# Two transformer layers over 16 samples: TensorE's second feed-forward product of one sample moved ahead of the first product of the next

**Trace summary.** The page is one execution under the profiler, slowest core; times in us unless marked ns, Lnnn a source line. Parts: engine busy times, 40 slices in busy tenths (PEclk is TensorE's granted clock), DMA queues, the critical chain, the costliest instruction groups (busy, mean ns, idle before and its releaser), DMA issues.

```text
span 1319.7 us, 25516 instructions
## 1 busy us (share of the span) xinstructions
PE 1198.9 (91%) x7780; PEld 990.0 (75%) x7780; DVE 997.0 (76%) x2940; ACT 942.3 (71%) x2309; POOL 501.9 (38%) x669
## 2 busy tenths in 40 slices
PE   4999878999999999999488999999868998999997
PEld 2899867888888888888357778888666666778886
DVE  4788756767776767667689999999857887577675
ACT  1356336888888888888257889888838988456665
POOL 1355513332332323333544331232255651245555
PEclk7899979999999999999689999999969999889999
DMA  8000003212212222122100000000000000000000
GB/s 293 4 9 10 10 3 143 45 45 42 41 39 43 45 41 44 40 47 53 32 13 14 17 13 1 4 9 8 9 20 18 18 14 1 1 13 19 20 19 26
DMA packets 42615, 42.45 MB, mean 32 GB/s; under 512 B 4320, under 2 KB 41440, under 8 KB 42096
## 3 DMA queue, kind: packets, MB, share of 16 engines
q1 hardware_dynamic: 42480, 40.82, 12.3%
HBM read 38.48 MB, written 2.33 MB: 31 GB/s over the span
## 4 chain that ended last, share of the span: by engine, by line
PE 64%; DVE 12%; issue 12%; POOL 6%; ACT 5%; DMA 1%; POOLq 0%; DVEq 0%; ACTq 0%
PE bank L260 13%; PE bank L261 12%; PE bank L262 12%; PE bank L1255 4%; PE bank L1634 4%; PE bank L1188 2%; POOL w_b L641 2%; DVE w_d L1772 2%; PE bank L1200 2%; PE bank L1211 2%; PE bank L332 2%; PE bank L1265 1%; ACT w_a L1654 1%; DVE st L287 1%; DVE xn L324 1%
## 5 line engine op out<-in xcount | busy, mean ns | idle before, releaser
L1042 DVE TENSOR_TENSOR lo_b<-w_ab,hi_b 128x512 fp32r<-128x512 f32 x256 | 206.2, 808 | 117.1 <-ACT hi_b L917 115.2
L916 ACT ACTIVATE w_ab<-bank,pb 128x512 f32<-128x512 f32 x256 | 176.5, 689 | 48.3 <-PE bank L262 31.0
L1078 POOL TENSOR_TENSOR summed_b<-summed_b,w_b 128x512 f32<-128x512 f32 x56 | 97.4, 1740 | 215.9 <-DVE w_b L1035 215.9
L917 ACT ACTIVATE hi_b<-bank,pb 128x512 fp32r<-128x512 f32 x256 | 174.9, 683 | 0.0
L308 POOL TENSOR_TENSOR ve<-mv,epsilons 128x2 f32<-128x2 f32 x128 | 28.9, 226 | 270.1 <-DVE mv L291 269.8
L260 PE MATMUL bank<-xp_hi,w_hi 128*128 128x512 f32 x256 | 117.6, 459 | 0.0
L1989 POOL TENSOR_TENSOR w_a<-w_a 128x512 f32<-128x512 f32 x64 | 83.0, 1296 | 87.8 <-ACT w_a L1728 87.4
L260 PE MATMUL bank<-hi_b,w_hi 128*128 128x512 f32 x256 | 101.9, 398 | 0.7 <-DVE lo_b L1042 0.7
L261 PE MATMUL bank<-xp_lo,w_hi 128*128 128x512 f32 x256 | 101.6, 397 | 0.0
L262 PE MATMUL bank<-xp_hi,w_lo 128*128 128x512 f32 x256 | 101.3, 396 | 0.0
L261 PE MATMUL bank<-lo_b,w_hi 128*128 128x512 f32 x256 | 100.8, 394 | 0.0
(11 more groups left out here) (275 smaller groups left out, 3537.4 us busy)
## 6 DMA issues: line engine op xcount, KB each, us to landing
G_b<-gates SPq DMA_DIRECT2D x128, 128.0 KB, 4.0
pw<-in_pw SPq DMA_DIRECT2D x1, 4096.0 KB, 14.1
gate<-modrow SPq DMA_DIRECT2D x64, 64.0 KB, 2.9
modb<-modrow SPq DMA_DIRECT2D x32, 128.0 KB, 2.9
X<-in_x SPq DMA_DIRECT2D x4, 512.0 KB, 10.9
out<-X SPq DMA_DIRECT2D x8, 256.0 KB, 2.9
pd<-in_pd SPq DMA_DIRECT2D x1, 1993.0 KB, 10.1
pa<-in_pa SPq DMA_DIRECT2D x1, 1921.5 KB, 10.3
```

The costliest lines, as they stand in the source:

```text
L916: nc.scalar.activation(r_b[:, g % 3, :], h_banks[g % 3][:, :], ACT.Relu, bias=bias)
L917: nc.scalar.activation(hi_b[:, c % 4, :], h_banks[g % 3][:, :], ACT.Relu, bias=bias)\
L1042: nc.vector.tensor_tensor(out=lo_b[:, c % 4, :], in0=r_b[:, (m * CHUNKS + c) % 3, :], in1=hi_b[:, c % 4, :].bitcast(fp32), op=ALU.subtract)\
L1078: nc.gpsimd.tensor_tensor(out=summed_b[m % 2], in0=src, in1=gated_b[:, e % 2, :], op=ALU.add).then_inc(SBP["s"], 1)
```

**Starting point.**

- time, median of 3 (lowest to highest): 1317.11 us (1313.64 to 1318.54)
- the profiled execution: its own time, its span: 1321.44 us, 1319.7 us
- busy over the span: PE, VectorE, ScalarE: 91%, 76%, 71%
- 697 to 835 us: PE, VectorE, ScalarE busy; granted clock: 131.29, 127.86, 114.99 us; 1.00
- 835 to 935 us: the same: 98.22, 91.93, 86.42 us; 1.00
- 935 to 990 us: the same: 38.78, 36.00, 29.69 us; 0.81
- 700 to 980 us: VectorE's `z2` addition (L1406) waits for PE L1255: 14.9 us in 28 waits, the longest 4.1 us
- 700 to 980 us: PE's first product (L260) waits for ScalarE's `v` copy (L1300): 1.2 us in 8 waits

**Reference program.**

```python
def _layer(x, sinu, ...):
    xl = _ln(x, ln1_g, ln1_b)
    q, k, v = ...                        # three 128 x 128 projections, rotary factors on q and k
    probs = jax.nn.softmax(jnp.einsum('bqhd,bkhd->bhqk', q, k), axis=-1)      # 2 heads of 64
    att = jnp.einsum('bhqk,bkhd->bqhd', probs, v).reshape(b_, s_, h_)
    x = x + att @ wo
    xl2 = _ln(x, ln2_g, ln2_b)
    hid = xl2 @ w1 + b1                  # 128 -> 512
    hid = hid * jax.nn.sigmoid(1.702 * hid)
    return x + hid @ w2                  # 512 -> 128
```

**Patch.** In TensorE's step the block of the second product is issued ahead of the block of the first product. Both keep their waits, operands and banks. The other engines' programs are the same as before.

```diff
                 if s.live(5):
                     ...
                     norm_transpose(pe, L2, 1, s.b(5), s.p(5), banks[0])
+                if s.live(7):
+                    pk = pc[s.layer(7)]
+                    b = s.b(7)
+                    pe.wait_ge(S["gl"], S.n("gl", b * 2 + 2))
+                    pe.wait_ge(S["z1"], S.n("z1", b + 4))
+                    pe.wait_ge(S["z2"], S.n("z2", b))
+                    for t in range(NT):
+                        for c in range(4):
+                            w2 = pk[:, ...]
+                            ins = nc.tensor.matmul(banks[7][:, t * 128:(t + 1) * 128], gl[:, c, t * 128:(t + 1) * 128],
+                                                   w2, start=(c == 0), stop=(c == 3))
+                    ins.then_inc(S["w2"], 1)
                 if s.live(6):
                     ...
                         for c in (2 * j, 2 * j + 1):
                             w = slice(c * 128, (c + 1) * 128)
                             ins = product(banks[1 + j][:, (c % 2) * T:(c % 2 + 1) * T], w1_hi_c[l][:, w],
                                           w1_lo_c[l][:, w], h2_hi_c[:, p, :], h2_lo_c[:, p, :], True, True)
                         ins.then_inc(S["h_mm"], 1)
-                if s.live(7):
-                    ... (the same eleven lines)
                 if s.live(3):
```

More of the change, by code:

```diff
@@ L1230, in step @@
                     norm_transpose(pe, L2, 1, s.b(5), s.p(5), banks[0])
+                if s.live(7):
[6 more added lines that the diff above has]
+                        for c in range(4):
+                            w2 = pk[:, columns(PACK_C, "w2").start + c * 128:columns(PACK_C, "w2").start + (c + 1) * 128]
+                            ins = nc.tensor.matmul(banks[7][:, t * 128:(t + 1) * 128], gl[:, c, t * 128:(t + 1) * 128],
+                                                   w2, start=(c == 0), stop=(c == 3))
+                    ins.then_inc(S["w2"], 1)
                 if s.live(6):
```

**Outcome.** Change in run time: +3.4%.

The kernel with the second product first takes 1363.93 us (median of four, 1363.3 to 1366.09) against 1317.82 us for the kernel before in the same series (1313.64 to 1320.69): ratio 1.0341, 95% interval 1.032 to 1.0362, so 46 us slower. The forecast was 1358 us, within 1340 to 1372.

The account below looks back on a forecast made before the run. The prediction took a loop through ScalarE and VectorE, which the change would close through `z1` and both products, to set the step. 1317 us plus 41 us (39 and 2) gave 1358 us, range 1340 to 1372 (8 chances in 10).

Parts of the forecast that it names:

- a loop through ScalarE and VectorE sets the step: Transformer phase: exponentials, `hid` activations, then VectorE's `gl`, statistics and row maxima, back to the exponentials, set the 9.28 us step.
- the first half of the first product would land 1.5 us too late: Transformer step: after `z1` and the second product, `hid` can begin at about 904.64 instead of 903.13, ending 1.5 us later.
- the gated values have no slack against the activations: VectorE's `gl` after `hid`: no slack, so row maxima, next exponentials and next `z1` all move by nearly 1.5 us.
- 26 steps at 1.5 us and 2 us for the rest: Transformer phase: some 26 full steps give 39 us; first and last steps together add 2 us.
- The way to the other side, a bound on TensorE and about 1302 us: Rival: TensorE is the bound, ScalarE's delay is absorbed, time about 1302 us; faster by over 0.5% had chance 0.05.
- The waits named, 14.9 and 1.2 us: In the TensorE rival, the only waits to vanish: 14.9 us for the second product, 1.2 us for the `v` copy.

**Why the prediction was right.**

The change made the kernel 46 us slower (1317.82 to 1363.93 us, ratio 1.0341, interval 1.032 to 1.0362), and the forecast was 1358 us, 41 us slower. The main cause of the measured outcome: ScalarE's eight activations of the first product start late. Before, the first product was ready 0.7 us ahead of ScalarE; after, ScalarE stands idle for 1.36 us in a steady step waiting for it (49.5 us in 31 waits, 0.5 us before), and VectorE's gated values, the statistics, the row maxima, and behind these the next exponentials and the next step's attention addition all follow at once. The average step grew from 9.28 to 10.77 us.

Once round the loop in the kernel before: the exponentials start at 900.11, ScalarE goes on without a gap to the end of the eight activations at 906.13, VectorE from the second half of the gated values (906.16) to the end of the row maxima at 909.26, and the next exponentials start at 909.30. That is 9.19 us, and the step there is 9.18 us.

```profile
900.11 0.47 ACT L1293 ACTIVATE w_a<-bank,w_d 128x256 f32<-128x256 f32 x1 [0.45 <-DVE w_d L1360]
...
909.30 0.47 ACT L1293 ACTIVATE w_a<-bank,w_d 128x256 f32<-128x256 f32 x1 [0.46 <-DVE w_d L1360]
```

- *That a loop through ScalarE and VectorE sets the step, though TensorE is 98% busy from 835 to 935 us.* Right, by the rows above. With three quarters of the second product left out and its place behind the first product kept, TensorE had 1.3 us less to do per step, some 40 us in all; the kernel took 1314.09 us, a ratio of only 0.9961 to the kernel before, and its steady steps were as long as before. The saved time turned into a wait of 1.25 us on TensorE, for ScalarE's copies of the transposed probabilities. The Trainium skill, Perfetto Trace Analysis, "Identifying the Most-Contended Engine", says that the share of matmul busy time is not a good measure of how near TensorE is to its roofline, and judges it by MFU (the share of the peak arithmetic rate that is reached) and the busy share of its weight loads instead. The matmul share misled in this trace too, with 98% busy and nothing to gain in the steady steps; the share of the weight loads was 82% in the same stretch (82.15 of 100 us), with VectorE 92% busy.
- *That the first half of the first product would land 1.5 us too late: the wait for the attention addition, then 1.87 us of the second product, then 0.95 us of its own.* Right, link by link. From the end of that addition to ScalarE's first activation the sum gave 2.94 us (904.64 - 901.70), and the trace after shows 2.88 us (924.72 to 927.60). Where the second product was given a bank of its own and didn't wait for the addition, ScalarE's wait fell to 0.60 us and the time to 1340.78 us. Where one half of the first product stayed ahead of the second product, the time was 1332.97 us. With the second product cut to a quarter, still ahead of the first, ScalarE's delay was 0.12 us in the step shown and the time was 1322.66 us. Each takes away part of the same delay, and each gives back its part: over the phase ScalarE waited for the first product for 49.5 us in the kernel after, 29.2 us with the bank of its own and 17.8 us with one half kept ahead, and the 31 steps took 46.1, 25.6 and 14.3 us more than before. With the quarter it waited 7.9 us, and the steps took 7.8 us more than with the quarter behind the first product.
- *That the gated values have no slack against the activations.* Right: VectorE now waits 0.98 us for the first half of them and 0.69 us for the second. The addition of the second product comes without a wait in the steady steps, as forecast, and gains nothing, since VectorE then waits for the activations anyway.
- *26 steps at 1.5 us and 2 us for the rest.* This term was too small by 5 us. By the starts of VectorE's addition of the second product, the first 27 steps grew from 251.2 to 293.0 us, 1.55 us each, and the last four from 36.5 to 40.8 us, 4.3 us. The forecast counted 26 full steps at 1.5 us; there were 27 at 1.55, which is 3 us of the 5. For the last steps it took VectorE's waits for the second product, up to 4.1 us each, to end earlier by about as much as the activations came later. They shrank less: the last three were 4.0, 4.1 and 3.8 us before and 1.9, 1.8 and 3.5 us after. The very last second product has no first product to change places with. ScalarE's waits for the first product were 3.0 to 3.6 us in the last three of its steps, where they were at most 0.27 us before. TensorE runs at a lower granted clock there in both kernels (0.81 before from 935 to 990 us, 0.77 after from 990 to 1034 us), and the second product takes up to 3.5 us of weight loads instead of 1.86 us in both (3.54 us at 982.90 before, 3.50 us at 1011.38 after); after, that length lies ahead of the first product. How much each of these makes of the 4.3 us was not taken apart.
- *The way to the other side, a bound on TensorE and about 1302 us.* It didn't come. VectorE's waits for the second product did vanish from the steady steps, and those that stay, 7.2 of 18.9 us, all lie in the last ones; but in the steady steps they had lain beside the loop. (The waits named, 14.9 and 1.2 us, would give 1301 us.)

Two causes of the 46 us can be told apart. Without the wait for the attention addition the kernel took 23 us less than with it (1340.78 us), with the whole product still ahead. With the wait kept and three quarters of the product left out, the order cost only 8.6 us. The two are not shares that add up, since both use up the same 0.7 us of slack.

The wait for the attention addition is there because the second product shares bank 7 with the attention output. The Trainium skill, PSUM — Partial Sum Buffer, "PSUM bank collisions raise a hardware error", asks that accesses be guarded by bank and quadrant, not by address, so other columns of the same bank would not have done away with it; no run here shows a collision. A free bank did away with it.

**What to carry to other kernels.**

In a software pipeline over engines with fixed orders, ask of each product not how old its inputs are but who waits for its result, and how long before that wait it is ready: here one had 0.7 us to spare and the other fed an addition beside the loop, so the one with the waiting reader had to go first. Putting work of length L ahead of a product with slack s costs about L plus any wait that L brings, less s, once per step. In the steady steps here, TensorE began the first of the two products 0.51 us after the start of the attention addition (924.82 - 924.31), where it had been 0.19 us (901.48 - 901.29). So the change should cost 1.86 + 0.32 - 0.70 = 1.48 us, and it cost 1.49 us (9.18 to 10.67 us). With only a quarter of the second product computed it should cost 0.52 + 0.32 - 0.70 = 0.14 us, and it cost 0.13 us (9.19 to 9.32 us). An engine that is 98% busy need not be the bound; follow one item once round the step, link by link, and compare that sum with the step's length.

**What the runs showed that was not expected.**

TensorE's busy share was a poor witness. It read 98% from 835 to 935 us while the step was set elsewhere, and fell to 84% (84.29 of 100 us in the same stretch) when three quarters of one product were left out, with the steady step unchanged.

The granted clock did not follow the lower load within the steady steps: it was 1.00, the full 2.4 GHz, with TensorE 98% busy before and 83% busy after from 835 to 935 us. Only in the last steps did it fall, in both kernels: to 0.67 after from 1000 to 1010 us, behind idle stretches of 2.55, 1.42 and 1.59 us on TensorE (ahead of 995.04, 997.55 and 1000.24), and to 0.66 before from 955 to 965 us, behind 1.69, 1.42 and 1.98 us. Both are means between the clock's two levels, 1.2 and 2.4 GHz.
